# The last tile of down in block 14's FFN moves one step on, and the opening is put in another order

**Profile.** How to read it: one execution, slowest core, us unless ns; L and a number is a source line. 1 busy time by engine, 2 the same in 40 slices (tenths; PEclk the granted TensorE clock), 3 DMA queues, 4 the chain that set the end, 5 groups by cost and what they waited for, 6 DMA issues and landing times.

```text
span 2367.5 us, 37627 instructions
## 1 busy us (share of the span) xinstructions
PE 2304.5 (97%) x12590; PEld 1041.4 (44%) x12590; DVE 1649.7 (70%) x4461; ACT 1346.4 (57%) x3749; POOL 683.7 (29%) x948
## 2 busy tenths in 40 slices
PE   7699999999999999999999999999999999999988
PEld 3344444444444444444444444444444444444433
DVE  7867677667767767776776767766776776777443
ACT  4847466474745647466574746647475564746610
POOL 7522323122231313323132232312223131332312
PEclk8799999999999999999999999999999999999989
DMA  6030221403122130221303022140312204022000
GB/s 154 20 78 13 72 54 38 89 20 73 36 66 60 36 91 19 58 51 49 77 20 96 13 72 54 38 89 19 70 39 64 63 33 92 21 57 52 28 10 18
DMA packets 162591, 124.50 MB, mean 53 GB/s; under 512 B 85967, under 2 KB 136271, under 8 KB 162383
## 3 DMA queue, kind: packets, MB, share of 16 engines
q1 hardware_dynamic: 161534, 121.32, 20.7%
q10 hardware_dynamic: 864, 0.79, 0.2%
HBM read 38.42 MB, written 16.78 MB: 23 GB/s over the span
## 4 chain that ended last, share of the span: by engine, by line
PE 89%; DVE 4%; ACT 2%; issue 2%; POOL 1%; DMA 1%; SPq 0%; POOLq 0%; DVEq 0%; ACTq 0%
PE dense L411 66%; PE psO L619 6%; PE psO L411 4%; PE score L605 4%; PE low L588 3%; PE score L588 3%; DVE st_ln L857 1%; PE low L605 1%; ACT arena L803 1%; PE low L509 1%; POOL rs_ln L1241 1%; PE score L509 1%; ACT score L729 1%; POOL arena L1417 0%; PE dense L426 0%
## 5 line engine op out<-in xcount | busy, mean ns | idle before, releaser
L411 PE MATMUL dense<-arena,wgu 128*128 128x512 f16 x3872 | 922.8, 379 | 0.9 <-DVE arena L959 0.9
L411 PEld LDWEIGHTS dense<-arena,wgu 128*128 128x128 f16 x3872 | 374.9, 97 | 399.9 <-issue 9.7
L411 PE MATMUL dense<-wdn,arena 128*128 128x512 f16 x2048 | 517.4, 379 | 2.6 <-POOL arena L1354 2.6
L1354 POOL TENSOR_TENSOR arena<-late,arena 128x512 f16<-128x512 f32 x176 | 203.3, 1155 | 846.2 <-DVE arena L995 635.8
L1170 DVE CUSTOM_DVE_ANT_0 low<-low,mmax 128x128 f32<-128x128 f32 (+3 forms) x672 | 278.6, 435 | 209.6 <-PE low L588 209.3
L729 ACT ACTIVATE low<-low,ncol 128x128 f32<-128x128 f32 (+3 forms) x672 | 300.4, 447 | 117.3 <-DVE ncol L1170 108.7
L803 ACT ACTIVATE arena<-score 128x512 f32<-128x512 f32 (+3 forms) x672 | 280.1, 438 | 140.6 <-PE score L605 140.2
L729 ACT ACTIVATE score<-score,ncol 128x384 f32<-128x384 f32 x352 | 214.2, 609 | 143.2 <-DVE ncol L1170 142.5
L411 PEld LDWEIGHTS dense<-wdn,arena 128*128 128x128 f16 x2048 | 192.5, 98 | 180.9 <-issue 9.3
L1170 DVE CUSTOM_DVE_ANT_0 score<-score,mmax 128x384 f32<-128x384 f32 x352 | 214.5, 648 | 73.8 <-PE score L588 70.4
L1417 POOL TENSOR_SCALAR_AFFINE_SELECT arena<-arena 128x512 f32<-128x512 f32 x240 | 169.8, 707 | 255.5 <-ACT arena L803 255.5
(11 more groups left out here) (212 smaller groups left out, 2776.5 us busy)
## 6 DMA issues: line engine op xcount, KB each, us to landing
qst<-arena SPq DMA_DIRECT2D x384, 64.0 KB, 2.1
kst<-arena SPq DMA_DIRECT2D x186, 128.0 KB, 2.6
xin<-x SPq DMA_DIRECT2D x16, 1024.0 KB, 5.4
late<-x SPq DMA_DIRECT2D x64, 256.0 KB, 2.8
out<-late SPq DMA_DIRECT2D x64, 256.0 KB, 2.0
qst<-mrow SPq DMA_DIRECT2D x96, 8.0 KB, 1.9
wgu<-wo_t SPq DMA_DIRECT2D x1, 1024.0 KB, 13.3
wgu<-wq_down SPq DMA_DIRECT2D x1, 768.0 KB, 4.7
```

Source lines behind the costliest of these rows:

```text
L411: ins = nc.tensor.matmul(dst, w, a, start=first and k == 0, stop=last and k == len(tt) - 1)
L1354: nc.gpsimd.tensor_tensor(ht[:, 1, m, :], tb[:, m % 2, :], ht[:, 0, m, :], ALU.subtract).then_inc(sem["hl"], 1)
```

**Starting point.**

| what | value |
|---|---|
| time, median of 3 | 2368.43 us |
| profiled execution: time, span | 2369.24 us, 2367.5 us |
| PE (TensorE matmul) busy | 2304.5 us, 97% |
| DVE (VectorE) busy | 1649.7 us, 70% |
| ACT (ScalarE) busy | 1346.4 us, 57% |
| POOL (GpSimd) busy | 683.7 us, 29% |
| PE's part of the chain that ended last | 89% |

**Computes.**

```python
def attn(h):                                   # h [16, 512, 512]
    q = h @ Wq_down.T @ Wq_up.T                # 16 heads of 32
    c = h @ Wkv_down.T
    k, v = einsum(c, k_up), einsum(c, v_up)
    s = q @ k.T / sqrt(32) - slope * abs(i - j)     # causal
    return softmax(s) @ v @ Wo.T
def ffn(h):                                    # codes: FP4 with a scale for each 128 inputs
    gate, up = split(h @ dequant(gate_up).T)   # 2 x 1408
    y = (silu(gate) * up) @ dequant(down).T
    return y / sqrt(mean(y * y) + 1e-6)
x = x + layernorm(attn(layernorm(x)))
x = x + layernorm(ffn(layernorm(x)))
```

**Change tried.** The last of the four down tiles of sequence 14 (`HELD`) is not multiplied in step 15, but in step 16, right behind Wo's products; its moments, normalisation, sum and store move there too. In step 15 the down products left are spread over the same slots. The x that is the residual of step 16 is loaded into `xin` in one transfer during step 15. Step 16 starts the first down tile when 9 of the 11 pieces of the hidden layer are there, and its last normalisations are two VectorE operations (`y_last`) with no GpSimd sum behind them. In the opening x is transposed between the third and the fourth merged chunk of Wq, and the decoding of down's codes is cut in four pieces, which VectorE does in slots 11, 13, 15 and 17 of block 0.

```diff
-FFN_JOBS = {"WO": 0, "F": 4, "D": 4 + 2 * MI}
+FFN_JOBS = {"WO": 0, "D3": 4, "F": 5, "D": 5 + 2 * MI}
+HELD = NT - 1
+DECODE_SLOTS = (11, 13, 15, 17)
...
-def cut(slot):
+def cut(slot, nxt=True):
 
     todo = ALL_PRODUCTS - D_TAIL - F_FIRST
-    return F_FIRST + int(todo * sum(PER_SLOT[:slot]) / sum(PER_SLOT) + 0.5)
+    at = F_FIRST + int(todo * sum(PER_SLOT[:slot]) / sum(PER_SLOT) + 0.5)
+    if nxt or at <= UP_PRODUCTS:
+        return at
+
+    down = ALL_PRODUCTS - D_TAIL - UP_PRODUCTS
+    return UP_PRODUCTS + int((at - UP_PRODUCTS) * (down - D_PRODUCTS) / down + 0.5)
...
+        merge_bank = [psO] + dense
+        def residual(att):
+
+            return x1 if att else xin
...
-                for c in range(KC):
-                    for r in range(3):
-                        ins = nc.tensor.matmul(wide_dense[c][:, :], raw_wqd[:, r, P * c:P * c + P], raw_wqu[:, r, :],
-                                               start=r == 0, stop=r == 2)
-                    ins.then_inc(s_prep_mm, 1)
...
+            def down_terms(i):
+
+                tt = terms(lambda s, m: ht[:, s, m, P * i:P * i + P], lambda s, m: wdn[:, s, m, :], MI - 1)
+                return tt + [(ht[:, s, MI - 1, P * i:P * i + P], wdn[:, 0, MI - 1, :]) for s in range(2)]
+
             def step(t, att, ffn, nxt):
                 j = jobs(t)
+                limit = ALL_PRODUCTS if nxt else ALL_PRODUCTS - D_PRODUCTS
...
                     for c in range(KC):
                         transposes(c, lambda i: xin[:, i, P * c:P * c + P])
+                    merge(KC - 1)
...
+                if not att:
+                    open_job(t, j["D3"])
+                    pe.wait_ge(sem["hl"], val("hl", t, 0))
+                    products(bank(t, j["D3"])[:, :], down_terms(HELD)).then_inc(sem["dense"], 1)
...
-                        pe.wait_ge(s_prep_lo, KC)
+
+                        pe.wait_ge(s_prep_lo, 1)
...
-                    for i in range(NT):
+
+                    ffn_down(0, 0, D_PRODUCTS - 5)
+                    ffn_down(0, D_PRODUCTS - 5, D_PRODUCTS)
+                    for i in range(1, NT):
                         ffn_down(i, 0, D_PRODUCTS)
...
-                    run(cut(NS), ALL_PRODUCTS)
+                    run(cut(NS, nxt), limit)
...
-            def decode_down():
+            def decode_down(piece):
 
                 ts = nc.vector.tensor_scalar
                 words, low3, sign = packed[:, GUW:W], bits1[:, 0:DNW], packed[:, 0:DNW]
-                dve.wait_ge(s_dn, 16)
-                dve.wait_ge(s_bits, 6)
-                ts(low3, words, 0x07070707, 2, ALU.bitwise_and, ALU.logical_shift_left).then_inc(s_dbits, 1)
-                ts(sign, words, 0x08080808, 4, ALU.bitwise_and, ALU.logical_shift_left).then_inc(s_dbits, 1)
-                dve.wait_ge(s_dbits, 2)
-                nc.vector.tensor_tensor(codes[:, 0, GUW:W], low3, sign, ALU.bitwise_or).then_inc(s_dbits, 1)
-                dve.wait_ge(s_dbits, 3)
-                ts(low3, words, 0x70707070, 2, ALU.bitwise_and, ALU.logical_shift_right).then_inc(s_dbits, 1)
-                ts(sign, words, -0x7F7F7F80, None, ALU.bitwise_and).then_inc(s_dbits, 1)
-                dve.wait_ge(s_dbits, 5)
-                nc.vector.tensor_tensor(codes[:, 1, GUW:W], low3, sign, ALU.bitwise_or).then_inc(s_dbits, 1)
+                if piece == 0:
+                    dve.wait_ge(s_dn, 16)
+                    dve.wait_ge(s_bits, 6)
+                    ts(low3, words, 0x07070707, 2, ALU.bitwise_and, ALU.logical_shift_left).then_inc(s_dbits, 1)
+                    ts(sign, words, 0x08080808, 4, ALU.bitwise_and, ALU.logical_shift_left).then_inc(s_dbits, 1)
+                elif piece == 1:
+                    dve.wait_ge(s_dbits, 2)
+                    nc.vector.tensor_tensor(codes[:, 0, GUW:W], low3, sign, ALU.bitwise_or).then_inc(s_dbits, 1)
+                elif piece == 2:
+                    dve.wait_ge(s_dbits, 3)
+                    ts(low3, words, 0x70707070, 2, ALU.bitwise_and, ALU.logical_shift_right).then_inc(s_dbits, 1)
+                    ts(sign, words, -0x7F7F7F80, None, ALU.bitwise_and).then_inc(s_dbits, 1)
+                else:
+                    dve.wait_ge(s_dbits, 5)
+                    nc.vector.tensor_tensor(codes[:, 1, GUW:W], low3, sign, ALU.bitwise_or).then_inc(s_dbits, 1)
...
+                def y_last(i):
+
+                    link(t, nc.vector.tensor_scalar(stage[:, i % 2, :], stage[:, i % 2, :], mv["lo"][:, i, 0:1], None,
+                                                    ALU.subtract))
+                    linked(t)
+                    dve.wait_ge(sem["rs"], val("rs", t, norm_of_y(i, att, nxt)))
+                    nc.vector.scalar_tensor_tensor(stage[:, i % 2, :], stage[:, i % 2, :], rs["lo"][:, i:i + 1],
+                                                   xin[:, i, :], ALU.mult, ALU.add).then_inc(sem["po"], 1)
...
-                        nc.vector.scalar_tensor_tensor(x1[:, i, :], z[:, i, :], rs["ln2"][:, i:i + 1], x1[:, i, :],
-                                                       ALU.mult, ALU.add).then_inc(sem["add2"], 1)
+                        nc.vector.scalar_tensor_tensor(residual(att)[:, i, :], z[:, i, :], rs["ln2"][:, i:i + 1],
+                                                       residual(att)[:, i, :], ALU.mult, ALU.add).then_inc(sem["add2"], 1)
...
-                    decode_down()
...
+                    y_copy(HELD, j["D3"])
+                    y_moments(HELD, j["D3"])
                     for m in range(MI):
                         gate(m)
                         up(m)
                         h_high(m)
+                        if m == 0:
+                            y_norm(HELD, 3, ve["ln1"][:, HELD:NT])
+                        if MI - NT <= m:
+                            i = m - (MI - NT)
+                            link(t, nc.vector.tensor_scalar(xin[:, i, :], xin[:, i, :], ve["ln2"][:, i:i + 1], None,
+                                                            ALU.subtract))
+                            linked(t)
                     for i in range(NT):
-                        y_copy(i)
-                        y_moments(i)
-                        y_norm(i)
+                        y_copy(i, j["D"] + i)
+                        y_moments(i, j["D"] + i)
+                        y_last(i)
...
+                        if slot in DECODE_SLOTS:
+                            decode_down(DECODE_SLOTS.index(slot))
...
                 if not att:
+                    power(t, "lo", 3, HELD, NT)
                     for m in range(MI):
                         h_low(m)
+                        if m == 0:
+                            y_add(HELD)
                     for i in range(NT):
-                        power(t, "lo", norm_of_y(i, nxt), i, i + 1)
-                        y_add(i)
+                        power(t, "lo", norm_of_y(i, att, nxt), i, i + 1)
...
+                        elif part == 1:
+                            sp.wait_ge(sem["pv"], val("pv", t, X_STAGES))
+                            sp.dma_start(xin[:, :, :], rows(x[t, :, :])).then_inc(sem["xres"], 16)
...
+                if not att:
+                    sp.wait_ge(sem["po"], val("po", t, 1))
+                    sp.dma_start(out[t - 2, P * HELD:L, :], stage[:, HELD % 2, :]).then_inc(sem[f"out{HELD % 2}"], 16)
```

More of the change, by code:

```diff
@@ L40 @@
 COUNTS = {
-    "dense": (0, 13, 43, 43), "freev": (0, 9, 35, 35), "freea": (0, 4, 8, 8), "spare": (0, 4, 4, 4),
+    "dense": (0, 13, 43, 42), "freev": (0, 9, 35, 34), "freea": (0, 4, 8, 8), "spare": (0, 4, 4, 4),
     "sparefree": (0, 4, 4, 4), "hi": (0, 13, 13, 13), "xt": (0, 64, 64, 0),
@@ L46 @@
     "oh": (0, 4, 4, 4), "ol": (0, 4, 4, 4), "kst0": (0, 48, 48, 48), "kst1": (0, 48, 48, 48), "kst2": (0, 48, 48, 48), "kst3": (0, 48, 48, 48), "qstk0": (0, 48, 48, 48), "qstk1": (0, 48, 48, 48), "qstk2": (0, 48, 48, 48), "qstk3": (0, 48, 48, 48), "qstk": (0, 192, 192, 192), "xin": (16, 16, 16, 0),
[3 rows of a table removed]
-    "hl": (0, 0, 11, 11), "chain": (8, 31, 68, 52), "guess": (0, 2, 2, 2), "series": (0, 14, 14, 14),
[3 rows of a table added]
+    "hl": (0, 0, 11, 11), "chain": (8, 31, 68, 48), "guess": (0, 2, 2, 2), "series": (0, 14, 14, 14),
 }
@@ L53 @@
 BOTH_JOBS = {"WO": 0, "C": 4, "Q": 5, "K": 7, "Q1": 11, "V": 13, "F": 17, "D": 17 + 2 * MI}
-FFN_JOBS = {"WO": 0, "F": 4, "D": 4 + 2 * MI}
-TAKES = {"WO": "a", "C": "v", "Q": "v", "K": "v", "Q1": "v", "V": "a", "F": "v", "D": "v"}
+FFN_JOBS = {"WO": 0, "D3": 4, "F": 5, "D": 5 + 2 * MI}
+TAKES = {"WO": "a", "C": "v", "Q": "v", "K": "v", "Q1": "v", "V": "a", "F": "v", "D": "v", "D3": "v"}
 HALF = H * NT // 2
+HELD = NT - 1
 AHEAD = 46
@@ L72, with norm_of_y @@
 X_BEFORE = 3
-def norm_of_y(i, nxt):
-    return i + (4 if nxt and i else 3)
+def norm_of_y(i, att, nxt):
+    return i + (4 if nxt and i or not att else 3)
 def norm_of_x(ffn):
@@ L132, in act_units, with done, up_done, down_done @@
     return sum(1 for n in ACT_UNITS if n <= u)
```

(123 more changed lines are left out.)

**Estimate beforehand.** TensorE was taken to bound the kernel nearly everywhere, so gains come where it waits. Terms 6.2 + 2.6 + 1.3 + 1.3 + 1.0 = 12.4 us gave 2356.0 us, range 2352.0 to 2360.0.

**Outcome.** The kernel needs nearly the same time, 0.24% less.

The changed kernel took 2362.12 us (median of 19 runs, 2358.89 to 2364.73), the kernel before 2368.43 us (19 runs, 2365.78 to 2371.7). The ratio is 0.9976, 95% interval 0.997 to 0.9983: 6.3 us faster, about half of the 12.4 us forecast, and outside the range of 2352 to 2360. The profiled execution has a span of 2360.4 us, against 2367.5 before.

A forecast was written before the change was run, and what follows sets the result against it.

The forecast's parts named there:

- Moving a down tile of 6.95 us out of a full step into idle time saves 6.2 us: From step 15's full late slots into step 16's idle 10.88 us: saves 6.95 us less 0.7 us, 6.2 us.
- 0.7 us are lost to waits on exponentials in step 15: Step 15's late slots: ScalarE is not yet the limit, but 0.7 us is taken off for waits on exponentials.
- The clock may stay up after the shorter gap, 1.3 us, half of 2.6: Step 16's transposes and first gate products: with some 4 us idle left, the clock may stay up, gaining 1.3 us.
- The first down tile no longer waits for the last hidden piece, 2.6 us: Step 16, before the first down tile: the gap from 2329.44 to 2332.05 closes, gaining 2.6 us.
- GpSimd's sum leaves the ending, 1.3 us: Kernel's end: the 1.26 us GpSimd sum leaves the path, the subtraction hiding behind the power; gains about 1.3 us.
- The opening brings 1.0 us net: Opening: 2.50 us ScalarE idle and about 0.7 us from earlier transposes come back, less 2.2 us decoding delay.
- The feared way to slower: Late slots paced by exponentials, held tile delaying gates 6.95 us, decoding costing 5 us: about 2376 us; slower chance 0.02.

**Why the prediction was right in direction and wrong in size.**

The kernel became 6.3 us faster, not 12.4. **The main cause of the missing 6.1 us is a new wait at the start of the last step.** Its first Wo products had to wait 2.6 us for VectorE to read the last down tile of step 15 out of PSUM, and the first 27 of them then took 7.67 us instead of 5.93. With that read-out put ahead of the attention split, and each Wo tile waiting for its own bank's user only, the kernel took 2358.74 us, against 2362.64 for the changed kernel on the same chip: 3.9 us. The 6.3 us that did come are nearly all from the other changes: with the moved tile put back into step 15 the kernel took 2362.54 us, 5.7 us under the kernel before (2368.26).

- **"Moving a down tile of 6.95 us out of a full step into idle time saves 6.2 us": wrong, and the step that failed.** The tile did fit into the gap, which shrank from 10.9 to 4.3 us. But step 15, up to the first Wo product, became only 2.60 us shorter. Before the change Wo's first tile waited for the user of its own bank, the last down tile but two, read out long before (2223.72 us), and the last read-out (2251.14) ran beside Wo's products. With one down tile fewer the banks fall differently, and in the changed kernel Wo's first three tiles all wait for the very last read-out, though the first one's own bank had been read out by 2230.08. That last read-out sat on VectorE behind the split of the attention output, and that behind ScalarE's copy. The forecast looked at the time of the products and not at what their time had been hiding, nor at which read-out the next stage waits for. The tile was complete near 2241.7 us and its read-out started at 2243.84. The Trainium skill, "Perfetto Trace Analysis", section on the Tensor Engine instruction, says that VectorE and ScalarE work strictly first in, first out; by that rule a read-out issued behind a waiting split cannot go ahead of it, and the trace agrees: the split started at 2242.77 and the read-out at 2243.84. With the tile put back into step 15, all else kept, the kernel took 2362.54 us: the move as made was worth nothing measurable. With the read-out first and the waits mended it is worth 3.8 us, of the 6.2 (7.5 with the clock) that were forecast. The two mends ran only together, so how the 3.9 us divide between the wrong wait and VectorE's order stays open.
- **"0.7 us are lost to waits on exponentials in step 15": less than half of what was lost, 1.8 us.** TensorE idled 0.68 us for a row sum of ScalarE and 0.57 us for VectorE's logarithms of the row sums, 1.25 us in all, and 0.5 us more went without an idle row (6.95 less the 5.2 us that step 15 gained once the wait for the read-out was gone). ScalarE's 13 us busy in 20 said that its throughput sufficed; the chain of row sum, logarithm and transpose had been covered by the products that were thinned out there. This was read from the traces, not tried.
- **"The clock may stay up after the shorter gap, 1.3 us, half of 2.6": no.** No row stood behind the 2.6. After 4.3 us of idle time the granted clock still went down, to 0.54 over 2272 to 2276 us; over 2260 to 2280 us it was 0.83 and, in a second profile of the same kernel, 0.74, against 0.66 before. The stretch from ScalarE's first copy to the first gate product went from 17.41 to 17.07 us only, and the stretch behind it, less the 2.6 us wait, from 81.92 to 81.84. The clock then cost time where none was forecast: over 2244 to 2249 us it was 0.66, behind the new 2.6 us wait, and that is the 1.7 us of slow Wo products. The Trainium skill, "TensorE: Matmul & The Clock Gate", section "Wait — 56ns, not 53.3ns?", gives 215.7 ns from one back-to-back matmul of 512 columns to the next at full clock on this chip. The trace agrees within 2%: 5.93 us for 27 is 220 ns each; 7.67 us is 284.
- **"The first down tile no longer waits for the last hidden piece, 2.6 us": right.** The stretch from the first gate product to the last read-out became 2.69 us shorter, and the 2.6 us wait left the list.
- **"GpSimd's sum leaves the ending, 1.3 us": right,** 1.11 us, from 7.63 to 6.52.
- **"The opening brings 1.0 us net": not contradicted, and not shown.** With the old opening put back the kernel took 2364.24 us, 1.6 us more, with intervals some 2 us wide on each side. The first of block 0's row sums ended 3.8 us earlier (43.40 against 47.18 us), the last 1.9 us earlier (102.41 against 104.33). So 1.9 us of the lead went again over block 0, where 2.2 was forecast for the decoding in slots 11 to 17; that the decoding took them is not shown.
- **The feared way to slower** (late slots held by exponentials, a delayed gate, the decoding at full cost) came only in part: the late slots lost 1.8 of 6.95 us, and the held tile's read-out did not delay the gates (81.84 us from the first gate product to the last read-out, 81.92 before without the 2.6 us wait).

With the read-out repaired the kernel is 9.5 us faster than before (2358.74 against 2368.26), and 12.4 us would still have been 2.9 too much: the clock's 1.3 and about 1.0 of step 15 are the larger part.

The decoding's cost, in VectorE's timeline of the changed kernel around slot 11 (an integer operation pair in front of a score tile):

```profile
59.33 0.57 DVE L959 TENSOR_SCALAR arena<-arena 128x704 int32<-128x704 int32 x1
59.82 0.52 DVE L960 TENSOR_SCALAR arena<-arena 128x704 int32<-128x704 int32 x1
60.25 0.29 DVE L1236 CUSTOM_DVE_ANT_0 low<-low,mmax 128x128 f32<-128x128 f32 x1
```

and where it had been, ahead of block 0, VectorE now starts on the first score tile 4.5 us earlier (46.39 us before):

```profile
41.93 0.30 DVE L1236 CUSTOM_DVE_ANT_0 low<-low,mmax 128x128 f32<-128x128 f32 x1 [1.41 <-PE low L619]
```

**What to carry to other kernels.**

Work that is moved off a full engine also takes away the cover it gave to others: before counting its whole duration as gain, list what is read out, split or copied behind it and which buffer the next stage opens with. When a job leaves a rotation of buffers, work out again which earlier job each later one must wait for. Put a read-out that frees a bank ahead of work on the same engine that still waits for something else, and let each job wait for the last user of its own bank and not for the last of all. An idle gap is priced with the clock behind it: here 2.6 us of waiting and the slow products behind it cost 3.9.

**What the runs showed of the hardware.**

A short wait can lower TensorE's clock or not. Behind the 2.6 us ahead of Wo the 27 products took 7.67 us in all three profiles that had the wait (in the third, with the old opening, too), but the 2.62 us ahead of the first down tile, before the change, left the clock at full level:

```profile
2329.00:2335.00 6.00, 3.38 (x16) 1.40 (x15) 1.17 (x2) 0.00 (x0) 1.15 (x1) 1.00 0.01 3
```

What told the two apart is open. The clock also differs between profiles of one kernel (0.83 and 0.74 over the same 20 us). Part of the longer low stretch fell into idle time: from ScalarE's first copy of a Wo tile to the last read-out these two profiles differ by 0.6 us (98.91 and 99.53). With the gap of 10.9 us two profiles, of the kernel before and of the one with the tile put back, differ by 1.9 us. Single profiles cannot settle differences of that size, and the conclusions above rest on the timed runs.
